# A rebuilt front stage for a pre-norm mixer and gated MLP layer on eight cores

## The diff under test

All work is put in one block; only semaphores order it. `x` is loaded in 8 chunks instead of 4, and the first gate and up weight loads wait until the last chunk has landed. The preset of `wd_grp` for the first group moves from VectorE to GpSimd. Statistics are products with a 128x128 matrix of 1/2048, which leaves mean and mean square on every partition. Each of the 8 butterfly levels works on `W_b_state` itself, and two transposes and two products make one 64x64 matrix `g_sb` of the whole rank chain. The projection has its column means taken off beforehand. `D_vec` times the normalised `x` is a product with diagonal matrices (a high and a low half), added to the same sum as the rank chain, and the sums of the second norm follow in the same loop. In the first MLP step four gate and four up sums advance together, feature chunk by feature chunk. The store is 16 transfers, each issued after its chunk's last sum.

```diff
         @blk.sync
...
+            per = KC // NX
+            for q in range(NX):
+                y.dma_start(x_v[:, per * q:per * (q + 1), :],
+                            u_v[:, per * q:per * (q + 1), :]).then_inc(x_in[q], 16)
+            for c in range(KC):
+                y.wait_ge(acc_done, 32 * (NG - 1) + 2 * c + 2)
+                y.dma_start(out_v[:, c, :], xk(c)).then_inc(out_st, 16)
+            y.wait_ge(out_st, 16 * KC)
...
             for m in range(4):
                 g.memset(wgbuf[:, m * D:(m + 1) * D], -128.0)
                 g.memset(wubuf[:, m * D:(m + 1) * D], -128.0)
+            g.memset(wd_grp[:, :], -128.0)
             g.drain().then_inc(wbuf_preset, 1)
             g.wait_ge(wbuf_preset, 1)
+            g.wait_ge(x_in[NX - 1], 16)
             for m in range(4):
                 g.dma_start(wgbuf[:, m * D:(m + 1) * D], wg_d[m, :, :],
                             accum_op=ALU.add).then_inc(wg_in[m], 16)
                 g.dma_start(wubuf[:, m * D:(m + 1) * D], wu_d[m, :, :],
                             accum_op=ALU.add).then_inc(wu_in[m], 16)
...
+            t.wait_ge(ident_set, 1)
+            t.wait_ge(bfly, 16)
...
             for k in range(KC):
...
+                sq = (k % 4) * T
+                t.wait_ge(x_cast, k + 1)
+                for hh in range(2):
...
+                    t.matmul(MU[:, lo:hi], onesb[:, :], xlnk(k, lo, hi), start=st, stop=sp)
+                for hh in range(2):
...
+                    mm = t.matmul(Y0[:, lo:hi], wbr_c[:, k * 128:(k + 1) * 128],
+                                  xlnk(k, lo, hi), start=st, stop=sp)
+                mm.then_inc(t1_mm, 1)
+                t.wait_ge(x_sq, k + 1)
+                for hh in range(2):
...
+                    mm = t.matmul(SQ[:, lo:hi], onesb[:, :], xsq[:, sq + lo:sq + hi],
+                                  start=st, stop=sp)
+                mm.then_inc(ln1_mm, 1)
...
+            t.wait_ge(diag_done, 32)
...
+            def sums2(k):
+                st, sp = (k == 0), (k == KC - 1)
+                sq = (k % 4) * T
+                t.wait_ge(x1_bf, k + 1)
...
+                    t.matmul(MU[:, lo:hi], onesb[:, :], xlnk(k, lo, hi), start=st, stop=sp)
+                t.wait_ge(x1_sq, k + 1)
...
+                    mm = t.matmul(SQ[:, lo:hi], onesb[:, :], xsq[:, sq + lo:sq + hi],
+                                  start=st, stop=sp)
+                mm.then_inc(ln2_mm, 1)
...
+            for c in range(KC):
+                t.wait_ge(xr_done, c + 1)
+                if c >= 2:
+                    t.wait_ge(x1_done, c - 1)
...
+                    t.matmul(Y[c % 2][:, lo:hi], t3w[:, cs], t3x[:, lo:hi],
+                             start=True, stop=False)
+                    t.matmul(Y[c % 2][:, lo:hi], diag[:, cs], xlnk(c, lo, hi),
+                             start=False, stop=False)
+                    mm = t.matmul(Y[c % 2][:, lo:hi], diag[:, D + c * 128:D + (c + 1) * 128],
+                                  xlnk(c, lo, hi), start=False, stop=True)
+                mm.then_inc(y_mm, 1)
+                if c >= 2:
+                    sums2(c - 2)
+            sums2(KC - 2)
+            sums2(KC - 1)
+            for m in range(2):
+                t.wait_ge(wg_in[m], 16)
+                t.wait_ge(wu_in[m], 16)
             for k in range(KC):
+                t.wait_ge(xln_done, k + 1)
+                for i in range(4):
+                    lo, hi = half(i % 2)
+                    mm = t.matmul(GB[i], gate_w(i // 2, k), xlnk(k, lo, hi),
+                                  start=(k == 0), stop=(k == KC - 1))
+                    if k == KC - 1:
+                        mm.then_inc(gate_mm, 1)
+                    mm = t.matmul(UB[i], up_w(i // 2, k), xlnk(k, lo, hi),
+                                  start=(k == 0), stop=(k == KC - 1))
+                    if k == KC - 1:
...
+            def rstd(n, sums):
+                s.wait_ge(sums, KC)
...
+                    s.activation(var_sb[:, lo:hi], MU[:, lo:hi],
+                                 AF.Square).then_inc(mu_sq, 1)
...
+                    s.activation(var_sb[:, lo:hi], var_sb[:, lo:hi], AF.Ln,
+                                 bias=eps_sb[:, :]).then_inc(ln_done, 1)
...
+                    s.activation(rb[:, lo:hi], var_sb[:, lo:hi], AF.Exp,
+                                 scale=-0.5).then_inc(r_done, 1)
...
+            rstd(0, ln1_mm)
+            for c in range(KC):
+                s.wait_ge(x1_done, c + 1)
+                s.copy(xlnk(c), xk(c)).then_inc(x1_bf, 1)
+                if c >= 4:
+                    s.wait_ge(ln2_mm, c - 3)
+                s.activation(xsq[:, (c % 4) * T:(c % 4 + 1) * T], xk(c),
+                             AF.Square).then_inc(x1_sq, 1)
+            rstd(1, ln2_mm)
...
+            v.wait_ge(af_in, 32)
...
+            for lvl in range(8):
...
+                    v.wait_ge(bfly, 2 * lvl)
...
+                    v.tensor_scalar_mul(dst[:, :, j, :], src[:, :, 0, :], af_sb[:, col:col + 1])
+                v.drain()
...
+                    v.scalar_tensor_tensor(dst[:, :, j, :], src[:, :, 1, :],
+                                           af_sb[:, col:col + 1], dst[:, :, j, :],
+                                           ALU.mult, ALU.add).then_inc(bfly, 1)
...
+            for k in range(KC):
+                v.wait_ge(x_in[k * NX // KC], 16)
+                v.tensor_copy(xlnk(k), xk(k)).then_inc(x_cast, 1)
...
+                        v.tensor_scalar_mul(diag[:, c * 128:(c + 1) * 128], ident[:, :],
+                                            dv_sb[:, c:c + 1]).then_inc(diag_done, 1)
+                        v.tensor_scalar_mul(diag[:, D + c * 128:D + (c + 1) * 128], ident[:, :],
+                                            dvl_sb[:, c:c + 1]).then_inc(diag_done, 1)
...
+                v.tensor_mul(t3x[0:64, lo:hi], Y1[0:64, lo:hi], rb[0:64, lo:hi]).then_inc(t3_done, 1)
+                v.scalar_tensor_tensor(t3x[64:65, lo:hi], MU[64:65, lo:hi], -1.0,
+                                       rb[64:65, lo:hi], ALU.mult, ALU.mult).then_inc(t3_done, 1)
+            for c in range(KC + 1):
+                if c < KC:
+                    v.tensor_mul(xlnk(c), xlnk(c), rb[:, :]).then_inc(xr_done, 1)
+                if c >= 1:
+                    v.wait_ge(y_mm, c)
+                    v.tensor_add(xk(c - 1), xk(c - 1), Y[(c - 1) % 2][:, :]).then_inc(x1_done, 1)
+            v.wait_ge(ln2_mm, KC)
...
+            v.tensor_scalar_mul(mub[:, :], MU[:, :], -1.0).then_inc(mu_neg, 1)
...
+            for k in range(KC + 1):
...
+                    v.tensor_add(tmp_sb[:, (k % 2) * T:(k % 2 + 1) * T], xlnk(k),
+                                 mub[:, :]).then_inc(xm_done, 1)
+                if k >= 1:
+                    v.wait_ge(xm_done, k)
+                    v.wait_ge(r_done, 4)
+                    v.tensor_mul(xlnk(k - 1), tmp_sb[:, ((k - 1) % 2) * T:((k - 1) % 2 + 1) * T],
+                                 rb[:, :]).then_inc(xln_done, 1)
...
```

More of the change, by code:

```diff
@@ L4 @@
 from concourse.bass_utils import run_bass_kernel_spmd
+from contextlib import ExitStack
 F32 = mybir.dt.float32
 BF16 = mybir.dt.bfloat16
-I32 = mybir.dt.int32
+U8 = mybir.dt.uint8
 AF = mybir.ActivationFunctionType
@@ L13 @@
 T = 1024
+H = 512
 KC = 16
@@ L72, in build_nc @@
[L72 to L82, removed]
+    with nc.sbuf_tensor("wbr_f", [128, KC * 64], F32) as wbr_f:
+        pass
+    tmp_sb = sb("tmp_sb", [128, 2 * T], BF16)
+    wbr_c = sb("wbr_c", [128, KC * 128], BF16)
@@ new lines, in build_nc @@
+    t3w = sb("t3w", [65, D], BF16)
+    t3x = sb("t3x", [65, T], BF16)
+    t1_sb = sb("t1_sb", [64, T], BF16)
+    rb = sb("rb", [128, T], BF16)
+    mub = sb("mub", [128, T], BF16)
+    af_sb = sb("af_sb", [64, 32], F32)
+    q0_sb = sb("q0_sb", [64, 256], F32)
+    q1_sb = sb("q1_sb", [64, 256], F32)
+    qt_sb = sb("qt_sb", [128, 128], F32)
+    wcr_sb = sb("wcr_sb", [128, 128], F32)
+    g_sb = sb("g_sb", [64, 64], BF16)
+    dv_sb = sb("dv_sb", [128, KC], F32)
+    dvh_sb = sb("dvh_sb", [128, KC], BF16)
@@ new lines, in build_nc @@
+    dvl_sb = sb("dvl_sb", [128, KC], F32)
+    ident = sb("ident", [128, 128], F32)
+    onesf = sb("onesf", [128, 128], F32)
+    onesb = sb("onesb", [128, 128], BF16)
+    eps_sb = sb("eps_sb", [128, 1], F32)
+    front = ExitStack()
+    sbf = lambda name, shape, dt: front.enter_context(nc.sbuf_tensor(name, shape, dt))
+    xsq = sbf("xsq", [128, 4 * T], BF16)
+    diag = sbf("diag", [128, 2 * D], BF16)
+    var_sb = sbf("var_sb", [128, T], F32)
+    front.close()
+    h_sb = sb("h_sb", [128, GS * T], BF16)
@@ new lines, in build_nc @@
+    sg_sb = sb("sg_sb", [128, 2 * H], F32)
+    bank = [ctx.enter_context(nc.psum_tensor(f"bank{i}", [128, T], F32)) for i in range(4)]
+    MU, SQ, Y0, Y1 = bank
+    Y = (Y0, Y1)
+    small = Y1
+    GB = (bank[0][:, 0:H], bank[0][:, H:T], bank[1][:, 0:H], bank[1][:, H:T])
+    UB = (bank[2][:, 0:H], bank[2][:, H:T], bank[3][:, 0:H], bank[3][:, H:T])
```

(255 more changed lines are left out.)

403 lines of the change are left out of this document (55 added, 348 removed).

## The program it belongs to

```python
def layernorm(x):                       # over the 2048 features, eps 1e-5
    return (x - mean(x)) / sqrt(var(x) + eps)

n = layernorm(x)                                           # x: [1, 8192, 2048]
s = butterfly(n @ W_b_rank @ W_b_state, A)                 # 2048 -> 64 -> 256; 8 levels of 2x2
x = x + s @ W_c_rank @ W_c_model + D_vec * n               # 256 -> 64 -> 2048
n = layernorm(x)
g = n @ ((gate_w - 128) * gate_scale[:, None]).T           # 2048 -> 8192, 8-bit weights
u = n @ ((up_w - 128) * up_scale[:, None]).T
x = x + (silu(g) * u) @ ((down_w - 128) * down_scale[:, None]).T
```

## Baseline

| what | value |
|---|---|
| device time of the profiled execution | 1648.31 us |
| its span on the profiled core (the slowest) | 1646.7 us |
| spans of the eight cores | 1641.6 to 1646.7 us |
| TensorE (PE) busy | 1415.2 us, 86% of the span |
| VectorE (DVE) busy | 637.0 us, 39% |
| ScalarE (ACT) busy | 152.9 us, 9% |
| GpSimd (POOL) busy | 151.1 us, 9% |
| share of TensorE in the chain that ended last | 81% |
| HBM read, written, by one core | 59.98 MB, 8.39 MB |

### One profiled run, no edit

The page is one execution under the profiler, slowest core; times in us unless marked ns, Lnnn a source line. Parts: engine busy times, 40 slices in busy tenths (PEclk is TensorE's granted clock), DMA queues, the critical chain, the costliest instruction groups (busy, mean ns, idle before and its releaser), DMA issues.

```text
span 1646.7 us, 15911 instructions; the slowest of 8 cores (1641.6 to 1646.7 us)
## 1 busy us (share of the span) xinstructions
PE 1415.2 (86%) x6386; PEld 624.5 (38%) x6386; DVE 637.0 (39%) x957; ACT 152.9 (9%) x194; POOL 151.1 (9%) x166
## 2 busy tenths in 40 slices
PE   0342363999999999999999999999999999999993
PEld 0110011444444444444444444444444444444441
DVE  0346917224522353234422442344225422552141
ACT  0221340110000001100110011000100010001100
POOL 6000000110011001100110011001100110011000
PEclk9965576999999999999999999999999999999997
DMA  9300001732083208321732174126412542245005
GB/s 256 66 1 0 0 0 22 157 77 51 1 179 77 44 8 161 75 45 26 154 77 42 36 152 78 26 52 133 92 32 52 114 93 50 51 95 111 0 0 204
DMA packets 31815, 119.13 MB, mean 72 GB/s; under 512 B 2752, under 2 KB 2848, under 8 KB 31744
## 3 DMA queue, kind: packets, MB, share of 16 engines
q0 software_dynamic: 27520, 101.35, 31.1%
q1 hardware_dynamic: 4224, 16.78, 3.1%
HBM read 59.98 MB, written 8.39 MB: 42 GB/s over the span
## 4 chain that ended last, share of the span: by engine, by line
PE 81%; DVE 1%; issue 0%; DVEq 0%
PE PG L507 15%; PE PU L512 15%; PE PD L523 13%; PE PG L523 13%; PE PM L512 12%; PE PD L507 12%; DVE h_sb L567 0%; DVE x_sb L578 0%; DVEq L576 0%; DVEq L566 0%; DVEq L565 0%
## 5 line engine op out<-in xcount | busy, mean ns | idle before, releaser
L507 PE MATMUL PG<-xln,wgbuf 128*128 128x512 bf16 x1152 | 261.7, 380 | 37.0 <-PEq L395 28.5
L512 PE MATMUL PU<-xln,wubuf 128*128 128x512 bf16 x1152 | 260.4, 379 | 0.0
L523 PE MATMUL PD<-h_sb,wd_grp 128*128 128x512 bf16 x1024 | 231.4, 379 | 8.6 <-DVE h_sb L567 8.6
L523 PE MATMUL PG<-h_sb,wd_grp 128*128 128x512 bf16 x1024 | 231.5, 379 | 0.0
L512 PE MATMUL PM<-xln,wubuf 128*128 128x512 bf16 x896 | 202.5, 379 | 0.0
L507 PE MATMUL PD<-xln,wgbuf 128*128 128x512 bf16 x896 | 202.5, 379 | 0.0
L507 PEld LDWEIGHTS PG<-xln,wgbuf 128*128 128x128 bf16 x1152 | 112.6, 98 | 176.9 <-issue 43.7
L567 DVE SCALAR_TENSOR_TENSOR h_sb<-PU,us_sb,sg_sb 128x512 bf16<-128x512 f32 x72 | 54.0, 751 | 317.3 <-PE PU L512 315.2
L512 PEld LDWEIGHTS PU<-xln,wubuf 128*128 128x128 bf16 x1152 | 112.7, 98 | 135.9
L567 DVE SCALAR_TENSOR_TENSOR h_sb<-PM,us_sb,sg_sb 128x512 bf16<-128x512 f32 x56 | 42.0, 751 | 296.0 <-PE PM L512 296.0
L523 PEld LDWEIGHTS PD<-h_sb,wd_grp 128*128 128x128 bf16 x1024 | 99.6, 98 | 131.3 <-issue 12.3
(11 more groups left out here) (141 smaller groups left out, 465.8 us busy)
## 6 DMA issues: line engine op xcount, KB each, us to landing
wgbuf<-wg_d POOLq DMA_DIRECT2D x64, 512.0 KB, 4.9
wubuf<-wu_d POOLq DMA_DIRECT2D x64, 512.0 KB, 6.8
wd_grp<-wd_d POOLq DMA_DIRECT2D x16, 2048.0 KB, 17.7
x_sb<-u_in SPq DMA_DIRECT2D x4, 2048.0 KB, 26.1
out_d<-x_sb SPq DMA_DIRECT2D x4, 2048.0 KB, 17.1
wbr_sb<-wbr_d POOLq DMA_DIRECT2D x1, 256.0 KB, 10.6
wcm_sb<-wcm_d POOLq DMA_DIRECT2D x1, 256.0 KB, 14.7
wbs_sb<-wbs_d POOLq DMA_DIRECT2D x1, 32.0 KB, 12.1
```

What stands on the lines that cost most here:

```text
L507: mm = t.matmul(bg[:, :], wgbuf[:, wo + k * 128:wo + (k + 1) * 128], xlnk(k, hh * 512, (hh + 1) * 512), start=(k == 0), stop=(k == KC - 1))
L512: mm = t.matmul(bu[:, :], wubuf[:, wo + k * 128:wo + (k + 1) * 128], xlnk(k, hh * 512, (hh + 1) * 512), start=(k == 0), stop=(k == KC - 1))
L523: mm = t.matmul(PDX[sl % 4][:, :], wd_grp[:, ml * D + c * 128:ml * D + (c + 1) * 128], h_sb[:, ml * T + hh * 512:ml * T + (hh + 1) * 512], ...
```

## A guess before measuring

TensorE's products were taken to bound the kernel through the MLP. Front 112 + MLP 1346 + tail 6 = 1464 us, rounded up to 1468 us for unseen waits; range 1445 to 1505 us.

## Timing with the edit

The edit saved 10.3% of the run time.

The changed kernel takes 1479.7 us where the kernel before takes 1649.0 us (medians of five runs each): a ratio of 0.8975, 95% interval 0.8958 to 0.8993. One run of the changed kernel and two of the kernel before fell into a slower state (1733.6 to 1935.3 us), which the ratio leaves out. The profiled execution's span is 1477.9 us, against 1646.7 us.

What follows compares the result with a forecast made beforehand.

Steps and rivals of the forecast that it cites:

- the MLP: From first MLP product to store: TensorE bounds it, the change leaves its products alone, about 1346 us again.
- the front: Everything ahead of the first MLP product: it shrinks from 272 us, so the MLP starts near 112 us, 160 us earlier.
- the tail: Store behind the MLP: the last 0.5 MB chunk, with last sum and latency, takes about 6 us in place of 27.
- the loop over the 16 chunks: Residual loop: VectorE, ScalarE and TensorE side by side take about 2.3 us a chunk, 37 us in all, to 100 us.
- the sums follow the chunks: First norm: x lands in 27 to 35 us, 96 products take 21 us, first sums end at about 54 us.
- The first chain: From first sums to reciprocal deviation and rank terms: ten or so half-width passes with waits, 9 us, to 63 us.
- the time from the last sums of the second norm to the first MLP product: Second chain takes 9 us; normalising runs beside the first eight sums; from 100 us the MLP starts near 112 us.
- unseen waits: Whole kernel: the sum of 1464 us was rounded up to 1468 us for waits not seen.
- The loop at half the clock: Residual loop at half TensorE's clock: ten products of 0.43 us per chunk, 69 us, about 1500 us in all.
- An MLP at 0.88 of the clock: Strongest way to not faster: an earlier MLP is granted less clock, 1346 us become 1530, 1648 us in all.

## Review

### Why the prediction was right, and where its terms were off

The prediction said: the MLP bounds the kernel and keeps its 1346 us, the front falls from 272 to 112 us, the tail from 27 to 6 us, about 1468 us in all, range 1445 to 1505. The measured 1479.7 us lies inside, and the mechanism is the one forecast.

**The main cause of the 169 us less** is that the front became short: the first MLP product starts at 124.0 instead of 272.0 us, 148 of the 169 us; the store gave 24, and the MLP took 3 us more. Two things shortened the front. One is order: with the same instructions put in a row again (all multiplications, then the residual, then the squares and sums, then the normalising, then the MLP) the changed kernel took 1514.9 us, 35.2 us more, and its first MLP product started at 159.8 us. The other is that whole passes, chains and block boundaries went away and that the load became shorter; to these fall the other 112 us of the 148. In the kernel before, leaving out the passes for `D_vec` alone brought 56.6 us (1591.5 us), since no other engine had work beside them that took as long. That is an upper bound for this part, since the changed kernel does compute the term, on TensorE and with 16 multiplications on VectorE. The two chains behind the sums, with their one-partition arithmetic and broadcasts, took 20.2 and 17.5 us before (94.5 to 114.7 and 228.6 to 246.1 us). Now they leave TensorE waiting 6.2 and 5.4 us. How the remainder, at least 55 us, divides between the chains, the single 64x64 rank matrix (12 us of rank chain before, 148.4 to 160.4 us), the loading and the block boundaries is read from the traces and was not run one by one.

**`D_vec` on TensorE.** The prediction had the loop over the 16 chunks, which adds the residual and sums for the second norm, at 2.3 us a chunk with three engines side by side, 37 us in all; it took 39.0 us with its last sums. With that term on VectorE again the kernel took 1493.7 us, 14.0 us more, since VectorE then needs 3.16 us a chunk where TensorE's ten products need 2.17 us.

**The store.** Forecast 6 us from the last product to the end, measured 4 (1474.1 to 1477.9 us). With four transfers after the last sum the kernel took 1503.3 us, 23.6 us more.

**The step that was mis-sized** was "the sums follow the chunks": the sums of the first norm were to run while `x` landed and to end at about 54 us. They ended at 72 us, 18 us late. They follow VectorE, not the chunks. Its casts stand behind the eight butterfly levels in its queue, and TensorE's transposes and products of the rank matrix, which need the butterfly, stand ahead of the sums in TensorE's: they ran from 45.5 to 48.8 us, and the first sum came right behind. The butterfly took from 11.3 to 45.4 us: 10 us of work behind a stall of 23.9 us, while GpSimd wrote its presets. The change had doubled GpSimd's presets, from 14 to 28 us, by giving it `wd_grp`; the prediction has no term for that. With this preset alone back on VectorE the stall ended at 21.5 us with the last preset left, the first sums started at 34.9 us instead of 48.8, and the kernel took 1467.8 us, 11.9 us less than the change as made. About 2 us more of the 18 are the sums themselves, 23.2 us instead of 21: their first twelve products start 0.42 us apart, twice the forecast's 0.216.

**Smaller terms that offset each other.** The first chain, from these sums to the first residual product, took 7.8 us (9 forecast), and the time from the last sums of the second norm to the first MLP product 5.2 us (12 forecast). The MLP took 1350 us to its last product instead of 1346: its first products, up to 128.7 us, start 0.43 us apart and then 0.22, and one wait of 1.8 us for VectorE follows the first step.

**How much of the nearness is luck.** The sums came 18 us late and the loop took 2 us more; the two chains gave back 8, so that the front ended 12 us late. The MLP adds 4 and the tail takes off 2: 14 us above the forecast's sum of 1464 us, of which 4 us had been allowed for unseen waits. So an error of 18 us shows as 12. That the run with the preset put back lands on the forecast's 1468 us is luck too: its first sums end at 57.9 us, still 4 us late, and its MLP starts at 111.8 us, as forecast, only because of the shorter chains.

**The alternatives.** The loop at half the clock (69 us, 1500 us in all) did not come about, but for its start. TensorE's timeline of the changed kernel shows where the clock rose (start us, us, engine, line, operation):

```profile
83.56 0.63 PE L302 MATMUL bank<-t3x,t3w 65*128 65x512 bf16 x1
83.98 0.63 PE L304 MATMUL bank<-xln,diag 128*128 128x512 bf16 x1
84.41 0.42 PE L306 MATMUL bank<-xln,diag 128*128 128x512 bf16 x1
84.66 0.38 PE L302 MATMUL bank<-t3x,t3w 65*128 65x512 bf16 x1
84.88 0.38 PE L304 MATMUL bank<-xln,diag 128*128 128x512 bf16 x1
```

From 79.8 to 84.4 us the products start 0.43 us apart, the lower of the two clocks, and then 0.22 us apart, the upper. TensorE was busy 37.73 of the stretch's 39.0 us. An MLP at 0.88 of the clock did not come about in the profiled run either: 1.00 was granted from 152 to 1474 us.

### What to carry to other kernels

Where a profile shows stages in which one engine is busy and the others wait, a pass in them can count almost in full, as the 57.5 us of `D_vec` passes did here (56.6 came off). Cut passes first, then run what is left chunk by chunk side by side, so that the slowest engine per chunk sets the pace. Before work is moved to an idle engine, ask which other engine it can lock out and what stands in that engine's queue behind the blocked instruction. Size each stage by the queue that feeds it, not by its own work.

### What the runs showed of the hardware

VectorE's TENSOR_SCALAR on float32 in SBUF stood still for as long as GpSimd wrote presets. In four runs with nine presets the pair began between 9.8 and 11.3 us and ended at 35.2 us each time; with eight presets it ended at 21.5 us. In the two kernels that differ by the preset alone this was 23.9 and 11.8 us, and in both the pair ended within 0.2 us of the end of the last preset. The page "SBUF — State Buffer" of the Trainium skill (section "Who interferes with whom") says that `tensor_scalar` can enter a two-port mode, and that in such a mode VectorE contends with GpSimd: whoever issues first gets the pair of ports that both use "for the whole instruction", and the other is blocked. The traces agree that GpSimd's presets keep VectorE out; they do not show in which mode VectorE's instruction ran, nor VectorE keeping GpSimd out. But the wait was longer than an instruction: VectorE's pair began at 11.32 us during the third of nine presets, issued back to back, and sat through that one and the six behind it, with no turn between them. How other forms of VectorE's instructions fare beside such presets was not tried.
